# Block sums of the activations, moved from the normalisation stage into the query projection

**Profiler page.** How to read it: one execution, slowest core, us unless ns; L and a number is a source line. 1 busy time by engine, 2 the same in 40 slices (tenths; PEclk the granted TensorE clock), 3 DMA queues, 4 the chain that set the end, 5 groups by cost and what they waited for, 6 DMA issues and landing times.

```text
span 1522.2 us, 26128 instructions; the slowest of 8 cores (1510.9 to 1522.2 us)
## 1 busy us (share of the span) xinstructions
PE 1459.5 (96%) x10636; PEld 987.7 (65%) x10636; DVE 724.7 (48%) x1041; ACT 339.5 (22%) x450; POOL 91.9 (6%) x174
## 2 busy tenths in 40 slices
PE   4899999979999999999999999999899999999995
PEld 2454444436666767788844888844788845888742
DVE  6874223324444333366632556622556613675613
ACT  3663011121111111122210223201223211232300
POOL 0121000000000000000002100002000002000001
PEclk9788899999999999999999999999999999999998
DMA  7644567654476675955587755589655579644443
GB/s 210 209 152 140 121 148 162 162 117 113 130 198 157 150 192 157 281 158 153 152 249 225 231 151 149 151 249 242 202 150 153 156 244 267 203 149 150 151 140 105
DMA packets 85176, 265.55 MB, mean 174 GB/s; under 512 B 9537, under 2 KB 17985, under 8 KB 81730
## 3 DMA queue, kind: packets, MB, share of 16 engines
q1 hardware_dynamic: 69282, 190.48, 42.1%
q0 software_dynamic: 15776, 73.41, 19.1%
HBM read 218.24 MB, written 64.49 MB: 186 GB/s over the span
## 4 chain that ended last, share of the span: by engine, by line
PE 86%; DMA 6%; DVE 3%; issue 2%; ACT 1%; POOL 1%; DVEq 0%; POOLq 0%; SPq 0%; ACTq 0%
PE ps L226 84%; DMA sx<-x 6%; PE ps L342 1%; PE ps L660 1%; DVE fh L220 1%; DVE d_s L220 1%; DMA xt<-x 0%; POOL out L89 0%; POOL sx L89 0%; DVE d_g L220 0%; DVE s_fp L220 0%; DVE st L302 0%; DVE wo_lo L223 0%; DVE st L303 0%; ACT xnsc L330 0%
## 5 line engine op out<-in xcount | busy, mean ns | idle before, releaser
L226 PE MATMUL ps<-xs,ring 128*128 128x256 f16 x5376 | 590.0, 273 | 8.5 <-DVE d_s L220 6.4
L226 PEld LDWEIGHTS ps<-xs,ring 128*128 128x128 f16 x5376 | 526.4, 98 | 72.4 <-issue 10.0
L226 PE MATMUL ps<-ring,hA_hi 128*128 128x512 f16 x672 | 254.7, 379 | 0.0
L226 PE MATMUL ps<-ring,hA_lo 128*128 128x512 f16 x672 | 254.7, 379 | 0.0
L226 PEld LDWEIGHTS ps<-ring,hA_lo 128*128 128x128 f16 x672 | 65.8, 98 | 78.9
L226 PEld LDWEIGHTS ps<-ring,hA_hi 128*128 128x128 f16 x672 | 65.8, 98 | 78.8
L226 PE MATMUL ps<-xnT_hi,wqh 128*128 128x512 f16 x256 | 100.6, 393 | 0.0
L226 PE MATMUL ps<-xnT_lo,wqh 128*128 128x512 f16 x256 | 100.6, 393 | 0.0
L226 PE MATMUL ps<-xnT_hi,wql 128*128 128x512 f16 x256 | 100.5, 393 | 0.0
L226 PE MATMUL ps<-pT_hi,v_hi 128*128 128x128 f16 x544 | 92.4, 220 | 6.1 <-DVE invr L726 6.1
L220 DVE TENSOR_TENSOR hA_lo<-fh,hA_hi 128x1536 f16<-128x1536 f32 (+1 forms) x48 | 95.1, 2016 | 1.8 <-ACT hA_hi L215 1.8
(11 more groups left out here) (119 smaller groups left out, 1500.2 us busy)
## 6 DMA issues: line engine op xcount, KB each, us to landing
ring<-wst_scr SPq DMA_DIRECT2D x252, 512.0 KB, 4.1
pb<-wprep POOLq DMA_DIRECT2D x18, 1024.0 KB, 10.4
wst_scr<-tb SPq DMA_DIRECT2D x72, 256.0 KB, 5.1
xs<-xs_scr POOLq DMA_DIRECT2D x8, 1792.0 KB, 17.6
wst_scr<-pb SPq DMA_DIRECT2D x54, 256.0 KB, 3.1
xt<-x SPq DMA_DIRECT2D x16, 512.0 KB, 6.5
xs_scr<-s_sp POOLq DMA_DIRECT2D x16, 512.0 KB, 5.2
sscr<-stl SPq DMA_DIRECT2D x16, 512.0 KB, 2.7
```

Of the source, the lines that this page charges most:

```text
L226: return k.op("te", lambda e: e.matmul(out, lhsT, rhs, start=start, stop=stop, skip_group_check=shared), inc=inc)
```

**Timings so far.**

| what | value |
|---|---|
| times of three runs | 1742.38, 1524.05, 1738.79 us |
| the profiled execution's own time | 1523.7 us |
| its span, slowest core (core 6) | 1522.2 us |
| busy share PE / VectorE / ScalarE | 96% / 48% / 22% |
| chain that ended last | PE 86%, DMA 6%, DVE 3% |
| 20 to 60 us: PE busy, VectorE busy | 28.49 us, 31.50 us of 40 |
| 60 to 140 us: PE busy, VectorE busy, granted PE clock | 80.00 us, 59.10 us, 0.81 |
| 220 to 240 us: PE matmuls, VectorE busy, granted PE clock | 94, 6.38 us, 1.00 |
| 220 to 240 us: DMA share, moved | 0.77, 171 GB/s |

**Reference program.**

```python
xn  = layernorm(x)                                   # rows of 1024, eps 1e-5
q, k, v = split(xn @ w_qkv.T)                        # 512 columns each
s   = softmax(causal(q @ k.T * 512**-0.5)) @ v @ w_out.T + b_out
h   = silu(xn @ wg.T) * (xn @ wu.T)                  # hidden 3072, int weights / 127
out = x + s * silu(h @ wd.T)
```

**Change tried.** The sums are no longer formed from PSUM and a float32 copy (`sbf`) of the lower tile while the tile is normalised. Both tiles of a pair are now evicted from PSUM alike, in halves. In the query half of the projection stage, behind each even matmul group, `sums` first adds the two fp16 parts of the four blocks (`afp`), then forms S1 to S4 from these and casts them; behind the odd group that follows come the remainder and the spill. The buffers of the sums move to where the key parts will be written, so that the wait for the spills stands before the first key eviction instead of the first query eviction.

```diff
@@ -149,8 +149,9 @@
     qT = (place("qT_hi", [128, KQ, T], FP16, at=at(64)), place("qT_lo", [128, KQ, T], FP16, at=at(80)))
     kT = (place("kT_hi", [128, KQ, T], FP16, at=at(96)), place("kT_lo", [128, KQ, T], FP16, at=at(112)))
     vtk = (place("v_hi", [128, NT, DQ], FP16, at=at(128)), place("v_lo", [128, NT, DQ], FP16, at=at(144)))
-    sfp = place("s_fp", [128, 4, 512], F32, at=at(72))
-    ssp = [place(f"s_sp{i}", [128, 2, 4, 512], FP16, at=at(80 + 8 * i)) for i in range(2)]
+    afp = place("a_fp", [128, 4, 512], F32, at=at(96))
+    sfp = place("s_fp", [128, 4, 512], F32, at=at(104))
+    ssp = [place(f"s_sp{i}", [128, 2, 4, 512], FP16, at=at(112 + 8 * i)) for i in range(2)]
     wvf = place("wvf", [128, KD, DQ], F32, at=at(96))
     wvh = place("wvh", [128, KD, DQ], FP16, at=at(112))
     wvl = place("wvl", [128, KD, DQ], FP16, at=at(120))
@@ -169,7 +170,6 @@
             place(f"oaT_lo{i}", [128, KQ, 128], FP16, at=at(R3 + 34 + 2 * i))) for i in range(2)]
     stl = [place("stl0", [128, D], F32, at=at(R3 + 37)), place("stl1", [128, D], F32, at=at(60))]
     wof = [place(f"wof{i}", [128, D], F32, at=at(o)) for i, o in enumerate((R3 + 8, R3 + 12, R3 + 33, R3 + 37))]
-    sbf = place("sbf", [128, KD, 128], F32, at=at(R3 + 33))
     pb = [place(f"pb{i}", [128, 4, 1024], FP16, at=at(o)) for i, o in enumerate((R3, R3 + 8, 28, 36))]
     tbuf = [place(f"tb{i}", [128, 4, 1024], FP16, at=at(o)) for i, o in enumerate((R3 + 33, 44, 52))]
 
@@ -348,39 +348,40 @@
     spill = {}
 
     def evac_act(z):
-        for half in range(2):
-            cs = slice(4 * half, 4 * half + 4)
-            src = psC[:, half * 512:(half + 1) * 512].rearrange("p (c n) -> p c n", c=4)
-            k.wait("se", pe_turn[z, 0])
-            s_tok["he", half] = copy("se", xnT[0][:, z, cs], src)
-        k.wait("se", pe_turn[z, 1], s_tok.get("sums"), s_tok.get("lo"))
-        s_tok["sb"] = ps_free[1] = copy("se", sbf.rearrange("p c n -> p (c n)"), psB)
-        k.wait("se", s_tok["sb"])
-        s_tok["ho"] = copy("se", xnT[0][:, z + 8], sbf)
+        for h in range(2):
+            for half in range(2):
+                cs = slice(4 * half, 4 * half + 4)
+                src = (psC, psB)[h][:, half * 512:(half + 1) * 512].rearrange("p (c n) -> p c n", c=4)
+                k.wait("se", pe_turn[z, h])
+                s_tok[h, half] = copy("se", xnT[0][:, z + 8 * h, cs], src)
 
     def evac_ve(z):
-        for half in range(2):
-            cs = slice(4 * half, 4 * half + 4)
-            src = psC[:, half * 512:(half + 1) * 512].rearrange("p (c n) -> p c n", c=4)
-            k.wait("ve", s_tok["he", half])
-            xn_ok[z] = tt(xnT[1][:, z, cs], src, xnT[0][:, z, cs], ALU.subtract)
-        k.wait("ve", s_tok["ho"])
-        s_tok["lo"] = xn_ok[z + 8] = tt(xnT[1][:, z + 8], sbf, xnT[0][:, z + 8], ALU.subtract)
+        for h in range(2):
+            for half in range(2):
+                cs = slice(4 * half, 4 * half + 4)
+                src = (psC, psB)[h][:, half * 512:(half + 1) * 512].rearrange("p (c n) -> p c n", c=4)
+                k.wait("ve", s_tok[h, half])
+                ps_free[h] = xn_ok[z + 8 * h] = tt(xnT[1][:, z + 8 * h, cs], src, xnT[0][:, z + 8 * h, cs],
+                                                   ALU.subtract)
 
     def sums(z):
-        lo, hi = psC[:, 0:512], psC[:, 512:1024]
-        s21 = sbf[:, 0:4].rearrange("p c n -> p (c n)")
-        s22 = sbf[:, 4:8].rearrange("p c n -> p (c n)")
-        k.wait("ve", s_tok["sb"], s_tok.get("slo"))
-        t1 = tt(sfp[:, 0], s21, s22, ALU.add)
-        s_tok["sums"] = tt(sfp[:, 2], lo, s21, ALU.subtract)
+
+        t = []
+        for h in range(2):
+            for half in range(2):
+                cs = slice(4 * half, 4 * half + 4)
+                t.append(tt(afp[:, 2 * h + half].rearrange("p (c n) -> p c n", c=4),
+                            xnT[0][:, z + 8 * h, cs], xnT[1][:, z + 8 * h, cs], ALU.add))
+        k.wait("ve", *t)
+        a11, a12, a21, a22 = (afp[:, j] for j in range(4))
+        k.wait("ve", s_tok.get("slo"))
+        t1 = tt(sfp[:, 0], a21, a22, ALU.add)
+        tt(sfp[:, 2], a11, a21, ALU.subtract)
         k.wait("ve", t1)
-        t2 = tt(sfp[:, 1], sfp[:, 0], lo, ALU.subtract)
+        t2 = tt(sfp[:, 1], sfp[:, 0], a11, ALU.subtract)
         k.wait("ve", t2)
-        ps_free[0] = s_tok["s4"] = tt(sfp[:, 3], hi, sfp[:, 1], ALU.subtract)
-
-    def sums_hi(z):
-        k.wait("se", s_tok["s4"], spill.get(z - 2))
+        t4 = tt(sfp[:, 3], a12, sfp[:, 1], ALU.subtract)
+        k.wait("se", t4, spill.get(z - 2))
         s_tok["shi"] = copy("se", ssp[z % 2][:, 0], sfp)
 
     def sums_lo(z):
@@ -428,13 +429,9 @@
     evac_ve(0)
     wv_ok.append(wv_split(1))
     ln_stats(1)
-    sums(0)
     ln_factors(1)
     ln_apply(1)
-    sums_hi(0)
     x_load(2)
-    sums_lo(0)
-    spill_pair(0)
     ln_stats(2)
     ln_factors(2)
     for z in range(1, NP + 1):
@@ -450,23 +447,17 @@
         if not last:
             evac_act(z)
             evac_ve(z)
-            sums(z)
         if z + 1 < NP:
             ln_apply(z + 1)
             if z + 2 < NP:
                 x_load(z + 2)
         vd = [[vtk[hl][:, z - 1 + 8 * h] for hl in range(2)] for h in range(2)]
         th = evac_hi(*vt[0], vd[0])
-        if not last:
-            sums_hi(z)
         evac_lo(vt[0][0], th, vd[0])
         if 2 < z + 2 < NP:
             ln_stats(z + 2)
         th = evac_hi(*vt[1], vd[1])
         evac_lo(vt[1][0], th, vd[1])
-        if not last:
-            sums_lo(z)
-            spill_pair(z)
         if 2 < z + 2 < NP:
             ln_factors(z + 2)
         if z == NP - 2:
@@ -530,7 +521,9 @@
     bank_free[4] = bank_free[5] = (se_bbc,)
     bank_free[6] = bank_free[7] = (ps_free[0],)
     all_ok = (xn_ok[NP - 1], xn_ok[NT - 1])
-    q_room = (s_tok["slo"], spill[NP - 2], spill[NP - 1], ln_used[NP - 1, 1])
+    pe_v = k.tok("pe")
+    q_room = (ln_used[NP - 1, 1],)
+    sums_at = {2 * z: z for z in range(NP)}
     grp = 0
     for mi in range(8):
         if 1 <= mi < 7:
@@ -545,9 +538,19 @@
             t = mm_group(bank(b), terms)
             cols = slice(n * 512, (n + 1) * 512)
             dst = [x[:, mi % 4, cols] for x in (qT if mi < 4 else kT)]
+            if mi == 4 and n == 0:
+                q_room = (s_tok["slo"], spill[NP - 2], spill[NP - 1])
             t = evac_hi(b, t, dst, q_room)
             k.wait("ve", *q_room)
             evac_lo(b, t, dst)
+            if grp in sums_at:
+                if grp == 0:
+                    k.wait("ve", pe_v)
+                    k.wait("se", pe_v)
+                sums(sums_at[grp])
+            elif grp - 1 in sums_at:
+                sums_lo(sums_at[grp - 1])
+                spill_pair(sums_at[grp - 1])
             if grp in early_at:
                 prep_unit(early_at[grp])
             grp += 1
```

**Effect.** Run time stayed within half a per cent, up by 0.49%.

| | before | after |
|---|---|---|
| median of 21 runs each | 1521.29 us | 1529.14 us |
| ratio of the undisturbed runs | 1 | 1.0049, 95% interval 1.0038 to 1.006 |
| profiled execution's own time | 1523.7 us | 1524.12 us |
| span of the slowest core | 1522.2 us (core 6) | 1522.6 us (core 3) |

The change makes the kernel slower by half a per cent, about 7.5 us. Both kernels have executions in which one die runs at a clearly lower clock throughout; the ratio leaves these out, and the profiled executions are not of that kind.

A forecast was written before the change was run, and what follows sets the result against it. TensorE was taken to set the time, with VectorE's loop holding it up in the projection. From the profiled 1523.7 us, 24 to 26 us lost and 5 won made about 20 us slower: 1544 us, range 1521 to 1562.

The forecast's parts named there:

- Slower, with a loss in the projection: Query half of the projection: VectorE's loop outlasts TensorE's block, 24 to 26 us lost; kernel about 20 us slower.
- a round of about 32 us: Query half of the projection: VectorE's loop of sums, preparation, stores, weight load and split, against 20.4 us of TensorE.
- 24 to 26 us of waiting: Projection: TensorE waits about 12 us each in the fourth and fifth block, plus a few behind the last spill.
- A few more microseconds behind the last spill: First key eviction: it waits for the last spill, costing TensorE a few us more.
- Five microseconds won in the normalisation stage: Two TensorE waits before transposes, 6.3 and 5.0 us: about 2.4 us off each without the four adds, 5 us back.
- The strongest case for the other side: Projection: weight load comes early enough, the loop never closes, only the won 5 us show; kernel takes 1518 us.

**Why the prediction was right in its sign and wrong in its size.**

**The main cause.** Two effects of about the same size cancel. The sums on VectorE in the projection close a loop: preparation of a weight unit, its stores, the weight load behind them in SyncE's queue, the split of these weights, the sums, the next preparation. A round takes 32 us where TensorE needs 20.6 us, TensorE waits 18 to 31 us by core for the split, its clock falls in and after these waits, and the projection takes 204 to 212 us instead of 174. Against that the stage ahead begins the projection at 118 us instead of 150, because two TensorE gaps closed and the clock with them stayed up. With the weight load put ahead of the stores the changed kernel took 1495.87 us instead of 1529.14; with only the gaps put back it took 1560.09 us (1545.22 us in the profiled execution, where the projection began at 145 us).

**Slower, with a loss in the projection: right.** The prediction counted a round of about 32 us; rounds of 33.7, 32.4 and 30.9 us were measured between the ends of the preparations on the slowest core. It said 24 to 26 us of waiting: 19.4 us on the slowest core, and 31.5 us on core 0, which kept full clock between its waits. It placed the waits in the fourth and fifth block at 12 us each; they came ahead of the fourth to the seventh, 9.9 us at most. Beyond the waits the loss has a part that the sum left out: on core 0 the projection takes 207.3 us, of which 165.1 are work at full clock and 31.5 waits, so the 10.7 us left are put down to matmuls at a lowered clock; on core 3, the slowest, it is 212.3 - 165.1 - 19.4 = 27.8 us.

**A few more microseconds behind the last spill: wrong.** ScalarE waited 22.3 us for it at the first key eviction, and TensorE not at all: it had other banks to write.

**Five microseconds won in the normalisation stage: the step that failed.** The prediction took 2.4 us off each of two waits and nothing else. Measured were 32 us. Of the 11.3 us of waits 2.0 remained, so that term alone was 9.3 us and not 5: the transposes of pair 2 start without a wait in the trace after. The larger part, the remaining 23 us of the 32, is the clock. The trace before showed the stretch: on its slowest core the granted clock was 0.50, the 1.2 GHz level, in 28 to 34 us, behind the first gap, then 1.00, and 0.81, between the two levels, from about 39 us on. It was 0.50 again in 46 to 50 us, behind the second gap, and from 52 to 198 us 0.81 once more. Three windows of it (start:end, length, busy us and count of matmuls, weight loads, VectorE, ScalarE, GpSimd, then granted clock, DMA share, GB/s):

```profile
32.00:34.00 2.00, 2.00 (x9) 1.39 (x9) 1.61 (x1) 0.29 (x1) 0.00 (x0) 0.50 0.74 250
34.00:36.00 2.00, 2.00 (x11) 0.93 (x10) 1.90 (x4) 0.00 (x0) 0.73 (x2) 1.00 0.16 66
...
42.00:44.00 2.00, 0.00 (x0) 0.00 (x0) 2.00 (x4) 1.85 (x3) 0.00 (x0) 0.81 0.15 18
```

A stretch at 0.81 that TensorE fills to the end costs 19% of itself; the prediction priced the stage as if the stretch were given. With useless matmuls in the two gaps and all sums left in place, the six cores of the profiled execution without such a stretch, at 1.00, the 2.4 GHz level, but for a few us on two of them, began the projection at 135 to 136 us and finished about 26 us earlier than the two others (spans of 1486 to 1491 us against 1513 and 1517 us), and two of four executions took 1494.84 and 1499.96 us against 1522.0 us of the kernel before. With two gaps of 4.3 and 3.2 us put back into the changed kernel the projection began at 145 us instead of 118, 5.5 us of it for the gaps. Both runs put the clock at about 21 us: in the first the start came 14 us earlier with 6.8 us of new waits for the sums ahead of it, in the second it came 27 us later, 21 more than the gaps. Which of the two gaps matters was not tried; in the kernel before the stretch began ahead of the end of the second.

**The net.** 20 us were forecast, as 25 lost less 5 won; measured were about 7.5 us, as 29 to 39 lost by core less about 32 won; the cores that lost 39 set the time. The time of 1529.14 us is within the range given by luck and the width of the range: the gain was 27 us larger than counted, the loss up to 14 us larger, and the two errors partly cancel. The strongest case for the other side, that the loop never closes, is refuted by the rows: the weight split begins behind a 7.46 us wait for its load, and TensorE 9.89 us late behind the split.

**The slack that was not slack.** VectorE was busy for 6.38 us of 20 in the projection before the change, so its busy share promised room for the sums of a block. But 8 us of each round were a wait inside the loop, and 6 to 9 us of it were still there with the sums added. Loading the weights early in the kernel before changed nothing (ratio 1.0009, interval 0.9994 to 1.0023); the same edit in the changed kernel gave 33 us. It did not bring the round under TensorE's 20.6 us: about 28 us remained, of which VectorE was busy for 21.3, more than TensorE needs, and waited about 6 us for ScalarE's evictions behind the casts, so TensorE still waited 11 to 17 us. ScalarE's casts waited 32.7 us in all for earlier spills; what faster spills would give back was not tried.

**What to carry to other kernels.**

Before moving work to an engine that looks half idle, find what its idle time waits for: if the awaited transfer stands in a queue behind something that the same engine releases, the wait is part of a loop, and added work comes on top of it: here a round of 20.6 us of TensorE's work became one of 31 to 34 us. Read the granted clock of a stage before pricing a gap in it: here gaps of 5 us at the start decided the clock of the next 150 us. And compare two kernels stage by stage, for half a per cent in the sum was 32 us one way and 29 to 39 the other.

**What the runs showed of the hardware that was not expected.**

The stretch at 0.81 came soon after a climb out of 0.50. In core 3 of the changed kernel the clock was 0.50 at 186 to 194 us, behind a wait of 9.89 us, and 0.81 from 198 to 358 us, in every window but those behind further waits; in the kernel before all eight cores left 1.00 in the window of 38 to 40 us (0.84 to 0.91 there), and the stretch ended at 198 to 200 us in all of them. Not every climb led there: cores 0 and 1 of the changed kernel climbed out of 0.50 three times between 190 and 260 us and were back at 1.00 each time. With the two gaps filled, all eight cores still waited 1.9 to 2.3 us ahead of the transposes of pair 2; behind that wait the clock fell to about 0.50 on cores 1, 4, 6 and 7. Cores 6 and 7, neighbours, went on to 0.81; cores 1 and 4, whose neighbours 0 and 5 had not fallen, came back to 1.00. Why one climb ends at 0.81 and another at 1.00 stays open.

Neighbouring pairs of cores went together and not whole dies: in the profiled execution of the changed kernel cores 0, 1, 6 and 7 kept 1.00 after their waits while cores 2, 3, 4 and 5 went to 0.81, all four at 196 to 198 us. The windows that show it for core 0 and for core 3, 300 to 320 us:

```profile
300.00:320.00 20.00, 20.00 (x95) 9.09 (x93) 4.36 (x7) 2.27 (x4) 0.00 (x0) 1.00 0.54 197
```

```profile
300.00:320.00 20.00, 20.00 (x78) 8.27 (x76) 3.37 (x6) 2.39 (x4) 0.00 (x0) 0.81 0.59 197
```

With the same matmuls TensorE starts 95 on the one and 78 on the other. The Trainium skill, page "TensorE: Matmul & The Clock Gate", section "Seeing it yourself", tells of a limiter of 13/16 of the clock that takes a whole die and holds while the load lasts. By that, the trace agrees on the level (13/16 is 0.81) and differs on the rest: pairs of one die stood apart, and all eight cores ran at a mean of 1.00 from 400 to 1400 us, with TensorE busy 994 us or more of 1000 in the changed kernel. Where they differ, the measurement stands.
